# Graph attention and experts on one core: the first half of the kernel in another order, its last three groups in an order of their own

## The diff under test

In a step, TensorE multiplies the probabilities of group s-3 (not s-2) with vW right behind the first transposes, then come scores, q, k, the transposes of the second layernorm and of the probabilities of group s-2, then vW and v. ScalarE follows with Relu of the product (s-3), exponentials (s-2), v (s-1), and q, probabilities and k. VectorE adds group s-3 to x and takes its statistics first, then masks the scores of group s-1; vW is written at the step's end. The scores have two buffers. The steps end with group 15; the last three groups then run in lists of their own on every engine, with their second layernorm's root by a power on GpSimd, two of these groups normalised on ScalarE, and the means of the last five groups as TensorE products with a column of ones. The filler products of TensorE before routing go from 11 to 2 (those beside the last group's product go). The diff, cut to its core:

```diff
@@ GpSimd
             def step(s):
                 g = s - 1
-                if live(g) and not is_last(g):
+                if live(g):
                     pool.wait_ge(scores_masked, g + 1)
                     pool.wait_ge(neg_mask_ready, g + 1)
-                    nc.gpsimd.tensor_tensor(score[:, :], score[:, :], neg_mask[:, :],
+                    nc.gpsimd.tensor_tensor(score[:, g % 2, :], score[:, g % 2, :], neg_mask[:, :],
                                             ALU.add).then_inc(score_ready, 1)
                 g = s + 1
                 if live(g):
                     pool.wait_ge(ln_ready, g + 1)
...
-                if live(g) and not is_last(g):
+                if s == GROUPS - 1:
+                    negative_mask(s)
+                if live(g):
                     pool.wait_ge(ln_ready, g + 6)
                     pool.wait_ge(xnT_in_psum, g + 1)
                     normalise(g, (g + 1) % 2, 1, xl_ready)
-                g = s
-                if live(g):
-                    pool.wait_ge(adj_in[g], 16)
-                    wait(pool, score_ready, g)
-                    nc.gpsimd.tensor_scalar(neg_mask[:, :], group(adj_res, g), -1.0, NEG,
-                                            ALU.add, ALU.mult).then_inc(neg_mask_ready, 1)
-
-            for s in range(-1, GROUPS + 3):
+                if live(s) and s < GROUPS - 1:
+                    negative_mask(s)
+
+            def negative_mask(g):
+                pool.wait_ge(adj_in[g], 16)
+                wait(pool, score_ready, g)
+                nc.gpsimd.tensor_scalar(neg_mask[:, :], group(adj_res, g), -1.0, NEG,
+                                        ALU.add, ALU.mult).then_inc(neg_mask_ready, 1)
+
+            def drain():
+                g = GROUPS - DRAIN
+                pool.wait_ge(rel_ready, g + 1)
+                nc.gpsimd.tensor_tensor(group(x_res, g), group(x_res, g), rel[:, :],
+                                        ALU.add).then_inc(x1_ready, 1)
+                pool.wait_ge(half_ready, 1)
...
+                        pool.wait_ge(pool_prep, 2)
+                    else:
+                        pool.wait_ge(drain_prep, (2, 3)[n - 1])
+                    nc.gpsimd.tensor_tensor(drain_rstd[:, n, :], drain_var[:, n, :], neg_half[:, :],
+                                            ALU.pow).then_inc(drain_root, 1)
+                    if n < DRAIN - 1:
+                        pool.wait_ge(drain_root, n + 1)
+                        nc.gpsimd.tensor_tensor(drain_neg_mr[:, n, :], drain_neg_mean[:, n, :],
+                                                drain_rstd[:, n, :], ALU.mult
+                                                ).then_inc(drain_ln_ready, 1)
...
@@ ScalarE, one step
-                    wait(act, y_in_psum, g)
-                    nc.scalar.activation(probT[:, :], b_p[:, :], ACT.Copy).then_inc(probT_ready, 1)
+                if live(s - 3):
+                    relu_y(s - 3, odd)
+                if live(s - 2):
+                    exponentials(s - 2, par)
+                if live(s - 1):
+                    keep_v(s - 1)
+
...
+                if live(s - 4):
                     keep_xlT(s - 4)
-                if is_last(s - 1):
-                    exponentials(s - 1, odd)
                 g = s
                 if live(g):
...
-                if chained(s) and not is_last(s - 3):
+                if live(s - 2):
+                    keep_probT(s - 2)
+                if live(s):
+                    act.wait_ge(k_in_psum, s + 1)
+                    relu_of(kT, b_k, 1, k_ready)
+                if chained(s):
                     guess_rstd()
-                if live(g):
-                    act.wait_ge(k_in_psum, g + 1)
-                    relu_of(kT, b_k, 1, k_ready)
-                if is_last(s - 2):
-                    keep_xlT(s - 4)
...
@@ ScalarE, behind the last step
+
+            def drain():
+                g = GROUPS - DRAIN
+                exponentials(g + 1, (g + 1) % 2)
+                keep_v(g + 2)
+                keep_probT(g + 1)
+                relu_y(g, g % 2)
+                exponentials(g + 2, g % 2)
+                act.wait_ge(y_in_psum, g + 2)
+                act.wait_ge(rden_ready, g + 2)
+                act.wait_ge(x1_ready, g + 1)
+                relu_graphs(rel, b_q, (g + 1) % 2, range(G // 2), half_rel_ready)
+                keep_probT(g + 2)
+                relu_graphs(rel, b_q, (g + 1) % 2, range(G // 2, G), half_rel_ready)
+                act.wait_ge(y_in_psum, g + 3)
+                act.wait_ge(rden_ready, g + 3)
+                relu_graphs(kT, b_y, g % 2, range(G), rel_ready)
+                for n in range(DRAIN - 1):
+                    act.wait_ge(drain_ln_ready, n + 1)
+                    for j in range(G):
+                        op = nc.scalar.activation(graph(xl_res, (g + n) * G + j),
+                                                  graph(x_res, (g + n) * G + j), ACT.Identity,
+                                                  scale=drain_rstd[:, n, j:j + 1],
+                                                  bias=drain_neg_mr[:, n, j:j + 1])
+                    op.then_inc(xl_ready, 1)
+                keep_xlT(g - 1)
+                keep_xlT(g, b_p)
...
@@ VectorE, one step
-                def graph_layer_out(g):
+                g = s - 3
+                if live(g):
                     dve.wait_ge(rel_ready, g + 1)
                     nc.vector.tensor_tensor(group(x_res, g), group(x_res, g), rel[:, :],
                                             ALU.add).then_inc(x1_ready, 1)
                     dve.wait_ge(x1_ready, g + 1)
                     for j in range(G):
-                        op = nc.vector.bn_stats(stats[:, odd, G + j, :], graph(x_res, g * G + j))
+                        op = nc.vector.bn_stats(stats[:, par, G + j, :], graph(x_res, g * G + j))
                     op.then_inc(stats2_done, 1)
-
-                draining = s >= GROUPS
                 g = s - 1
                 if live(g):
                     dve.wait_ge(adj_in[g], 16)
-                    wait(dve, prob_ready, g)
+                    wait(dve, prob_ready, g - 1)
                     dve.wait_ge(scores_in_psum, g + 1)
-                    nc.vector.tensor_tensor(score[:, :], b_s[:, :], group(adj_res, g),
+                    nc.vector.tensor_tensor(score[:, odd, :], b_s[:, :], group(adj_res, g),
                                             ALU.mult).then_inc(scores_masked, 1)
...
-                    wait(dve, y_in_psum, g - 1)
-                    if g == 0:
-                        dve.wait_ge(wo_in, 16 * 2)
-                    dve.wait_ge(vw_in_psum, g + 1)
-                    nc.vector.tensor_tensor(by_graph(vw[:, odd, :]), by_graph(b_w[:, :]),
-                                            repeat(bo_bc[:, :], G), ALU.add).then_inc(vw_ready, 1)
...
-                    dve.wait_ge(prob_ready, g + 1)
-                    nc.vector.reciprocal(rden[:, par, :], den[:, par, :]).then_inc(rden_ready, 1)
                 if chained(s):
                     for j in range(lo, hi):
                         op = nc.vector.bn_aggr(mv[:, par, j, :], stats[:, par, j, :])
...
+                g = s - 2
+                if live(g):
+                    wait(dve, rel_ready, g - 1)
+                    dve.wait_ge(prob_ready, g + 1)
+                    nc.vector.reciprocal(rden[:, par, :], den[:, par, :]).then_inc(rden_ready, 1)
...
                 g = s - 1
-                if not draining or is_last(s - 2):
-                    mean_sums(s - 5)
-                if is_last(s - 2):
-                    graph_layer_out(s - 2)
+                mean_sums(s - 5)
                 refine(0)
...
+                if live(g):
+                    wait(dve, y_in_psum, g - 1)
+                    if g == 0:
+                        dve.wait_ge(wo_in, 16 * 2)
+                    dve.wait_ge(vw_in_psum, g + 1)
+                    nc.vector.tensor_tensor(by_graph(vw[:, odd, :]), by_graph(b_w[:, :]),
+                                            repeat(bo_bc[:, :], G), ALU.add).then_inc(vw_ready, 1)
...
@@ VectorE, behind the last step
+                dve.wait_ge(adj_in[g], 16)
+                dve.wait_ge(prob_ready, g - 1)
+                dve.wait_ge(scores_in_psum, g + 1)
+                nc.vector.tensor_tensor(score[:, g % 2, :], b_s[:, :], group(adj_res, g),
+                                        ALU.mult).then_inc(scores_masked, 1)
+                dve.wait_ge(scores_masked, g + 1)
+                dve.wait_ge(neg_mask_ready, g + 1)
+                nc.vector.tensor_tensor(score[:, g % 2, :], score[:, g % 2, :], neg_mask[:, :],
+                                        ALU.add).then_inc(last_score_ready, 1)
+                dve.wait_ge(last_score_ready, 1)
+                nc.vector.tensor_reduce(neg_max[:, g % 2, :], by_graph(score[:, g % 2, :]), AX.X,
+                                        ALU.max, negate=True).then_inc(max_ready, 1)
```

(218 more changed lines are left out.)

81 lines of the change are left out of this document (36 added, 45 removed).

## The program it belongs to

```python
xn = layernorm(x)
v, q, k = relu(xn @ Wv + bv), relu(xn @ Wq + bq), relu(xn @ Wk + bk)
scores = q @ k.T                                   # per graph, 128 x 128
att = softmax(scores * adj - 9e15 * (1 - adj))
x = x + relu(att @ v @ Wo + bo)
xl = layernorm(x)
logits = mean(xl, over the nodes) @ Wr + br        # per graph, 8 experts
w = top-2 of softmax(softmax(logits) * capacity factor), softmaxed again
y = sum over the two experts of w * (gelu(xl @ W1 + b1) @ W2 + b2)
out = x + layernorm(y + xl) * gamma + beta
```

## The kernel as it stood

| what | value |
|---|---|
| time, median of three runs | 266.74 us (265.88 to 268.08) |
| profiled execution: its time, its span | 269.44 us, 267.6 us |
| busy over the span: TensorE, VectorE, ScalarE, GpSimd | 249.1, 182.9, 202.3, 195.8 us |
| busy in 80 to 105 us: TensorE, VectorE, ScalarE, GpSimd | 24.25, 20.05, 22.72, 20.75 of 25 us |
| granted TensorE clock in 80 to 105 us, and in 132 to 139 us | 1.00, 0.84 of full |
| one step in the middle of the first half (masking of the scores starts at 77.44 and at 84.59 us) | 7.15 us |
| four transposes on TensorE in the chain of waits (78.06 us) | 0.55 us |
| last group's scores start on TensorE | 117.66 us |
| power of 128x4 on GpSimd (second half) | 1.05 us |

### Its profile

How to read it: one execution, slowest core, us unless ns; L and a number is a source line. 1 busy time by engine, 2 the same in 40 slices (tenths; PEclk the granted TensorE clock), 3 DMA queues, 4 the chain that set the end, 5 groups by cost and what they waited for, 6 DMA issues and landing times.

```text
span 267.6 us, 6964 instructions
## 1 busy us (share of the span) xinstructions
PE 249.1 (93%) x1774; PEld 213.3 (80%) x1775; DVE 182.9 (68%) x821; ACT 202.3 (76%) x656; POOL 195.8 (73%) x291
## 2 busy tenths in 40 slices
PE   7899999999999999997889979999999999999980
PEld 5567766677667777666778979999999999999980
DVE  3657878888888887778853766566656566655664
ACT  2368888889988998986428448888888888888890
POOL 4455687888888888862301096989999999999996
PEclk9999999999999999999979999999999999999996
DMA  6999973000000000000003333345545344444423
GB/s 185 279 290 293 264 251 87 1 0 4 0 1 2 0 1 1 4 0 0 4 19 101 113 132 110 101 147 157 157 136 159 119 158 138 157 139 146 130 65 113
DMA packets 39551, 27.86 MB, mean 104 GB/s; under 512 B 2651, under 2 KB 37046, under 8 KB 39526
## 3 DMA queue, kind: packets, MB, share of 16 engines
q1 hardware_dynamic: 38848, 27.12, 34.6%
q10 hardware_dynamic: 582, 0.27, 0.4%
q0 software_dynamic: 96, 0.20, 0.2%
HBM read 14.90 MB, written 4.23 MB: 71 GB/s over the span
## 4 chain that ended last, share of the span: by engine, by line
PE 62%; ACT 15%; issue 6%; POOL 5%; DVE 5%; DMA 4%; SPq 1%; DVEq 0%; POOLq 0%; ACTq 0%
ACT prob L517 9%; PE bank_q L1052 5%; PE bank_q L1133 5%; PE bank_y L1133 5%; PE bank_k L1052 5%; PE bank_y L1005 5%; PE bank_k L1133 5%; PE bank_p L1133 4%; PE bank_v L1144 4%; PE bank_t L1144 4%; PE bank_s L1144 4%; PE bank_w L1144 4%; ACT rel L527 4%; PE bank_p L997 3%; PE bank_t L997 3%
## 5 line engine op out<-in xcount | busy, mean ns | idle before, releaser
L385 POOL TENSOR_SCALAR xl_res<-x_res,neg_mean,rstd 128x128 f32<-128x128 f32 x122 | 60.6, 510 | 22.8 <-DVE rstd L701 22.8
L395 POOL TENSOR_TENSOR score<-score,neg_mask 128x512 f32<-128x512 f32 x15 | 19.1, 1271 | 15.8 <-DVE score L736 15.8
L422 POOL TENSOR_TENSOR x_res<-x_res,beta_bc 128x512 f32<-128x512 f32 x16 | 20.4, 1272 | 11.6 <-DVE w_bc L884 11.6
L627 ACT ACTIVATE xl_res<-xl_res,neg_mr,rstd (+1 forms) x60 | 26.8, 513 | 0.0
L619 ACT ACTIVATE hT<-bank_p,w_pick 128x128 f32<-128x128 f32 x64 | 18.3, 373 | 9.6 <-PE bank_p L1133 9.6
L619 ACT ACTIVATE hT<-bank_k,w_pick 128x128 f32<-128x128 f32 x64 | 18.3, 370 | 9.4 <-PE bank_k L1133 9.4
L517 ACT ACTIVATE prob<-score,neg_max 128x128 f32<-128x128 f32 x64 | 25.0, 413 | 0.5 <-DVE neg_max L718 0.5
L454 POOL TENSOR_TENSOR xl_res<-xl_res,b2bc 128x512 f32<-128x512 f32 x15 | 19.1, 1275 | 7.9 <-DMA b2bc<-bias_scratch 7.9
L997 PEld LDWEIGHTS bank_t<-ident,xl_res 128*128 128x128 f32 x128 | 15.1, 143 | 11.2 <-POOL xl_res L385 5.1
L1005 PEld LDWEIGHTS bank_y<-vw,probT 128*128 128x128 f32 x128 | 16.6, 191 | 8.6 <-issue 6.7
L910 DVE SCALAR_TENSOR_TENSOR xl_res<-bank_v,w_bc,xl_res 128x128 f32<-128x128 f32 x32 | 10.8, 337 | 15.6 <-PE bank_v L1144 13.6
(11 more groups left out here) (137 smaller groups left out, 727.4 us busy)
## 6 DMA issues: line engine op xcount, KB each, us to landing
w_pick<-w_sb SPq DMA_DIRECT2D x64, 129.0 KB, 2.0
x_res<-in_x SPq DMA_DIRECT2D x16, 256.0 KB, 5.4
b2bc<-in_adj SPq DMA_DIRECT2D x16, 256.0 KB, 5.5
b2bc<-bias_scratch SPq DMA_DIRECT2D x15, 256.0 KB, 3.4
out<-x_res SPq DMA_DIRECT2D x13, 256.0 KB, 3.4
w_sb<-in_L_ffn_W SPq DMA_DIRECT2D x1, 1024.0 KB, 7.0
out<-x_res SPq DMA_DIRECT2D x4, 128.0 KB, 1.9
out<-x_res ACTq DMA_DIRECT2D x2, 128.0 KB, 2.1
```

The lines of the kernel that those rows point to most:

```text
L385: op = nc.gpsimd.tensor_scalar(graph(xl_res, g * G + j), graph(x_res, g * G + j), neg_mean[:, par, n:n + 1], rstd[:, par, n:n + 1], ALU.ad ...
L422: nc.gpsimd.tensor_tensor(by_graph(group(x_res, g)), by_graph(group(x_res, g)), repeat(beta_bc[:, :], G), ALU.add).then_inc(shifted, 1)
L627: last = nc.scalar.activation(graph(xl_res, g * G + j), graph(xl_res, g * G + j), ACT.Identity, scale=rstd[:, at, j:j + 1], bias=neg_mr[:, ...
```

## Measured

Run time went up by 4.6%.

The changed kernel takes 280.13 us (median of four runs, 277.55 to 282.21), the kernel before 266.35 us (four runs, 265.88 to 268.08). The ratio is 1.0464, with a 95% interval of 1.0402 to 1.0527; it leaves out the execution of 282.21 us, which counts as slowed.

What follows compares the result with a forecast made beforehand. A one-step loop through four engines was to bound the first half: +16.4 us over twelve periods, -1.8 for the tail, -0.5 for steps 0 to 2, about +14, less 1 for overlap; predicted 280 us, range 273 to 286.

Steps and rivals of the forecast that it cites:

- A ring of one step: First half: a loop through TensorE, ScalarE's Relu, VectorE and GpSimd's normalising closes within one step, 1.37 us over the step before.
- The other way named: First half: loop has overlooked slack, TensorE's 6.9 us set the step, kernel 262 us; faster by over 1% given 0.06.
- The ring takes 8.5 us: Steps of the first half: durations before, summed from four transposes to normalising and the next transposes, give 8.5 us.
- Normalising with its handover to the transposes: Last part of the loop, GpSimd normalising the next group until TensorE's next transposes: 2.03 us.
- Statistics until the mask: Part of the loop on VectorE, statistics of group s-3 with the handover: 0.92 us.
- The four transposes: First part of the loop, on TensorE at the start of a step: 0.55 us.
- Relu and addition: Part of the loop after the product, Relu and VectorE's addition to x: 1.91 us.
- Twelve periods: First half, steps 3 to 15: the loop is closed, so twelve periods grow, +16.4 us in all.
- The new tail: Last scores to first routing product: 17.48 us before, about 15.7 summed for the new order, so -1.8 us.
- Steps 0 to 2: Start of the first half: these steps lack a product, about -0.5 us.
- The rest: From routing on: stays as before, since the experts fill TensorE.
- queues that overlap: Taken off the total of about +14 us: 1 us less, as queues overlap a little.

## Looking back

### Why the forecast of a slower kernel was right, and where its sizes were off

The main cause is the place of VectorE's work on group s-3. The change puts the product of probabilities and vW a step later, behind the first transposes of a step, and has VectorE add its result to x and take statistics before it masks the scores of group s-1. GpSimd adds to those scores before it normalises group s+1, and TensorE's next step begins with that group. This closes a ring through four engines within one step. It takes 8.23 us where the step before took 7.15, and TensorE sits idle for 1.33 us before the first transposes of a step. Moving only the mask ahead of the addition to x brought the kernel to 267.42 us, level with the kernel before (ratio 0.9999); normalising first on GpSimd, with the mask as late as ever, brought it to 264.55 us. Holding the mask up by 0.78 us with more VectorE work inside the ring made the step 0.74 us longer. The same work behind the mask was expected to cost next to nothing and cost 0.34 us, because it pushed GpSimd's making of the next mask onto the addition to x, which is in the ring and took 1.14 us instead of 0.81; where the two did not meet, the step stayed at 8.13 to 8.17 us.

The forecast, point by point:

- *A ring of one step sets the step.* Shown, by opening it in two places and by loading it. The other way named, that the ring has slack and TensorE's 6.9 us set the step, did not happen.
- *The ring takes 8.5 us.* It takes 8.23. Normalising with its handover to the transposes was put at 2.03 us and takes 1.81 (GpSimd from 86.77, TensorE at 88.58): in the trace before, TensorE was still at its product v and began the transposes 0.23 us after GpSimd's last instruction; in the trace after it stood waiting and began after 0.05. Statistics until the mask were put at 0.92 and take 0.79. The four transposes were put at 0.55 and the product follows after 0.49. Relu and addition were put at 1.91 and take 2.02, as the addition takes 0.81 us instead of 0.70: it now runs beside GpSimd's mask-making, in the kernel before beside its normalising, where GpSimd lost the time.
- *Twelve periods add 16.4 us.* They add 12.9 (85.32 us before, 98.24 after). This is the mis-sized term: 1.37 us a period were forecast and 1.08 came, and the 0.29 between them is what the ring was put too long (8.52 as summed, 8.23 measured).
- *The new tail saves 1.8 us.* From the last group's scores to the first product of the routing it was 17.48 us and is 15.68 (128.42 to 144.10): 1.80.
- *Steps 0 to 2 save 0.5 us.* They save 0.70.
- *The rest stays.* From the first product of the routing to the end it is 132.5 us before and 131.6 after.

The time of 280 us was met closer than the terms deserve, and that is in part luck. The forecast's terms gave 14 us, less 1 for queues that overlap, a term that no row shows. With the measured terms, 12.9 - 1.9 - 0.7 gives 10.3 us; the medians differ by 13.8 us, or by 12.6 without the longest execution. What else separates them was not found.

So the aim of the new order, less idle time of TensorE, had about 0.25 us a step to win, and the order of VectorE's and GpSimd's lists turned that into 1.08 us a step to pay. The tail's gain stands in the traces of the changed kernel and of the one with the ring opened on GpSimd (15.68 and 15.67 us against 17.48); in that one the steps are level with those before (7.17 and 7.15 us) and the kernel is 1.0% faster than the kernel before.

### What to carry to other kernels

When work is moved to another step of a pipeline, follow each engine's list from one instruction of TensorE to the same one a step later and add up the durations: a path that comes back within one step is a bound, however idle its engines look (from 80 to 105 us of the changed kernel's profile VectorE was busy for 79% of the time, GpSimd for 66%). Within a step, an engine should first do what the next step's first instruction hangs on, and only then what nobody waits for soon; two reorderings of one block each were worth about 12 and 15 us here. The chain of waits can hide such a ring as "issue" on one engine, so read the releaser of each row in the timeline as well.

### What the hardware showed beside this

VectorE's addition of two tiles in SBUF (128x512, float32) took 0.69 us where GpSimd did nothing beside it, 0.81 us where GpSimd's 0.62 us of making the next mask had begun 0.35 us earlier, and 1.14 us where both began together. In the kernel with the mask first it went the other way: VectorE's addition began 0.29 us ahead, and GpSimd's mask-making took 0.93 us. The Trainium skill, "SBUF — State Buffer", section "Who interferes with whom", says that a VectorE instruction with two inputs in SBUF contends with a GpSimd instruction that reads SBUF, that what they share is locked by one of them, and that the order of issue decides which of them waits. The rows of the mask-making agree in kind; VectorE lost about 0.15 us less than the overlap both times (0.12 of 0.27 and 0.45 of 0.60 us), where full blocking would cost the whole.

A pair of rows of the kernel before doesn't fit that order:

```profile
81.90 2.25 POOL L385 TENSOR_SCALAR xl_res<-x_res,neg_mean,rstd 128x128 f32<-128x128 f32 x4 [0.64 <-DVE rstd L701]
...
82.43 0.70 DVE L723 TENSOR_TENSOR x_res<-x_res,rel 128x512 f32<-128x512 f32 x1 [0.63 <-ACT rel L527]
```

The second of the four normalising instructions began at 82.33 by the profile, 0.10 us ahead of the addition, yet it was GpSimd that lost: this instruction took 0.96 us, the one before it 0.45, and the addition no more than 0.70. So by the starts that the profile shows, the first does not always win.

TensorE kept the full clock with an idle time of 1.33 us in every step of 8.23 us, and with 1.64 us in 8.57. With 2.08 us in steps of 8.97 us it fell to half in about every third step, so the load inside the ring cost more than its own 0.74 us: GpSimd's additions of steps 3 to 14 lay 9.14 us apart on average there.
